# A transformer layer's last stage: the order of TensorE's transposes among its products

**Profile.** One profiled execution on the slowest core, in us unless ns is written; L12 is line 12 of the kernel. 1 busy time (PEld: TensorE's weight loads), 2 busy tenths in 40 slices (PEclk: granted clock), 3 DMA queues, 4 the chain that ended last, 5 costly groups with the idle time before them and its releaser, 6 DMA issues.

```text
span 3538.0 us, 69114 instructions
## 1 busy us (share of the span) xinstructions
PE 3381.7 (96%) x27752; PEld 1520.3 (43%) x27752; DVE 3217.1 (91%) x3531; ACT 2664.5 (75%) x4946; POOL 761.7 (22%) x871
## 2 busy tenths in 40 slices
PE   7959999999999999999999999999999969999998
PEld 4523333333333333333333333333333336776675
DVE  5758999999999999999999999999999838988887
ACT  5624888888888888888888888888888844444444
POOL 5730111101011001101010110001000016665554
PEclk9966999999999999999999999999999989999999
DMA  5431222222212122111122221122111111211110
GB/s 150 172 116 42 102 93 79 93 93 96 86 72 83 64 78 105 73 56 71 61 87 71 99 83 51 54 77 84 67 70 55 36 52 49 83 44 41 41 35 21
DMA packets 132972, 264.18 MB, mean 75 GB/s; under 512 B 30022, under 2 KB 84518, under 8 KB 114214
## 3 DMA queue, kind: packets, MB, share of 16 engines
q1 hardware_dynamic: 123436, 251.38, 20.7%
q10 hardware_dynamic: 9216, 8.39, 0.7%
HBM read 173.11 MB, written 84.93 MB: 73 GB/s over the span
## 4 chain that ended last, share of the span: by engine, by line
PE 85%; ACT 5%; issue 3%; DVE 3%; DMA 2%; POOL 1%; SPq 0%; ACTq 0%; POOLq 0%; DVEq 0%
PE ps L673 35%; PE ps L726 31%; PE ps L806 8%; PE ps L816 4%; PE ps L646 3%; ACT arena L899 2%; DMA qst<-qk_parts 1%; PE ps L653 1%; PE ps L776 1%; PE ps L713 1%; ACT arena L890 1%; DVE arena L1050 1%; ACT v_all L957 1%; DMA arena<-in_xT 1%; ACT arena L947 0%
## 5 line engine op out<-in xcount | busy, mean ns | idle before, releaser
L1050 DVE TENSOR_REDUCE arena<-ps 128x1 f32<-128x1024 f32 x2048 | 2495.4, 1222 | 60.9 <-PE ps L673 44.7
L899 ACT ACTIVATE arena<-ps 128x512 f32<-128x512 f32 x4096 | 2220.2, 599 | 316.2 <-PE ps L713 231.8
L673 PE MATMUL ps<-kst,qst 48*128 48x512 f32 x4096 | 1518.4, 451 | 15.8 <-DVE arena L1050 14.3
L713 PE MATMUL ps<-qst,kst 51*128 51x512 f32 x4096 | 1491.1, 447 | 0.0
L726 PE MATMUL ps<-arena 128*32 128x256 f32 x16384 | 1309.5, 392 | 20.3 <-ACT arena L890 16.3
L673 PEld LDWEIGHTS ps<-kst,qst 48*128 48x128 f32 x4096 | 613.5, 188 | 873.0 <-DVE arena L1050 702.8
L726 PEld LDWEIGHTS ps<-arena 128*32 128x32 f32 x16384 | 326.3, 108 | 745.0 <-issue 407.1
L713 PEld LDWEIGHTS ps<-qst,kst 51*128 51x128 f32 x4096 | 605.4, 185 | 11.1 <-ACT arena L899 8.2
L1312 POOL TENSOR_TENSOR arena<-arena,ones 128x16 bf16<-128x16 f32 x64 | 14.3, 223 | 2306.2 <-DVE arena L1055 2306.2
L806 PE MATMUL ps<-wgT,arena 128*128 128x352 f32 x512 | 196.6, 466 | 15.6 <-ACT arena L940 15.6
L816 PE MATMUL ps<-wdT,arena 128*128 128x256 f32 (+1 forms) x768 | 181.2, 385 | 17.6 <-ACT arena L947 16.4
(11 more groups left out here) (104 smaller groups left out, 2094.5 us busy)
## 6 DMA issues: line engine op xcount, KB each, us to landing
qk_parts<-arena SPq DMA_DIRECT2D x32, 1024.0 KB, 6.7
kst<-qk_parts SPq DMA_DIRECT2D x128, 256.0 KB
qst<-qk_parts SPq DMA_DIRECT2D x128, 256.0 KB
qk_whole<-arena SPq DMA_DIRECT2D x16, 1024.0 KB, 6.1
arena<-qk_whole SPq DMA_DIRECT2D x16, 1024.0 KB, 5.1
kst<-qk_parts SPq DMA_DIRECT2D x128, 128.0 KB
qst<-qk_parts SPq DMA_DIRECT2D x128, 128.0 KB
att<-arena SPq DMA_DIRECT2D x256, 34.0 KB
```

Of the source, the lines that this page charges most:

```text
L673: mm = nc.tensor.matmul(ps[:, i % S_BANKS, :], q[SROW:SROW + STACK, qt * P:(qt + 1) * P], k[SROW:SROW + STACK, kc * CHUNK:(kc + 1) * CHUNK ...
L713: nc.tensor.matmul(ps[:, bank_of_t(g.c, i), :], kst[g.u % 2][first:first + ROWS, kb * P:(kb + 1) * P], qst[g.u % 2][first:first + ROWS, qb ...
L899: nc.scalar.activation(pt[kb % 2][:, qb * CHUNK:(qb + 1) * CHUNK], ps[:, bank_of_t(g.c, i), :], ACT.Exp).then_inc(p_ready, 1)
L1050: nc.vector.tensor_reduce(mx[g.u % 2][:, i // 2, i % 2:i % 2 + 1], ps[:, bank:bank + 2, :].rearrange("p b t -> p (b t)"), AX.X, ALU.max).t ...
```

**Timings so far.**

| what | before |
|---|---|
| time, median of 3 runs (lowest to highest) | 3533.39 us (3532.14 to 3539.1) |
| the profiled execution: time, span | 3539.83 us, 3538.0 us |
| TensorE matmul busy, whole span | 3381.7 us, 96% |
| VectorE busy, whole span | 3217.1 us, 91% |
| ScalarE busy, whole span | 2664.5 us, 75% |
| GpSimd busy, whole span | 761.7 us, 22% |
| TensorE matmul busy, 3000 to 3100 us | 95.16 us |
| VectorE busy, 3000 to 3100 us | 91.23 us |
| ScalarE busy, 3000 to 3100 us | 45.54 us |
| GpSimd busy, 3000 to 3100 us | 63.02 us |

**Task.**

```python
def fp4_quant_dequant(x):              # per block of 16 along the last dim
    xb = x.reshape(shape[:-1] + (shape[-1] // BLOCK, BLOCK))
    scale = jnp.maximum(jnp.max(jnp.abs(xb), axis=-1, keepdims=True) / 6.0, 1e-12)
    xn = xb / scale
    idx = jnp.searchsorted(_MID, jnp.abs(xn))
    q = _GRID[idx] * jnp.sign(xn) * scale
...
gate = fp4_linear(x, w_gate)           # fp4_linear rounds x and w, then multiplies
y = fp4_linear(x, w_up)                # 256 -> 704
h = jax.nn.silu(gate) * y
return fp4_linear(h, w_down)           # 704 -> 256
...
x = _layernorm(x + attn(x))            # the part above reads this x
x = _layernorm(x + ffn(x))
```

**Change tried.** TensorE's step was: x turned, projection, both halves of gate and up, h turned, down. It becomes: first half of gate and up, h turned, second half, x of the following tile turned, down, projection. ScalarE's list gets the order of that: norm1 and the copy of x go to the end of the step, one tile further ahead, and the copies of h stand between the two silu halves. On VectorE the scaling of h moves behind the rounding of x.

```diff
-            def gate_up(n):
-                pe.wait_ge(xhT_out, n.times(1, 1))
-                for hf in range(2):
-                    wait_after(pe, h_done, n.times(2, hf - 1))
-                    for ct in range(CT):
...
+            def gate_up(n, hf):
+
+                if hf == 0:
+                    pe.wait_ge(xhT_out, n.times(1, 1))
+                wait_after(pe, h_done, n.times(2, hf - 1))
+                for ct in range(CT):
...
-            run_straight(TILES, [(7, xT_tile), (1, proj), (7, gate_up), (9, hT_tile), (9, down)])
+
+            run_straight(TILES, [(7, lambda n: gate_up(n, 0)), (9, hT_tile), (7, lambda n: gate_up(n, 1)),
+                                 (6, xT_tile), (9, down), (0, proj)])
...
-            def silu(n):
-                wait_after(act, h_done, n.times(2, -2))
-                for hf in range(2):
-                    act.wait_ge(gu_psum, n.times(2, hf + 1))
...
+            def silu(n, hf):
+                if hf == 0:
+                    wait_after(act, h_done, n.times(2, -2))
+                act.wait_ge(gu_psum, n.times(2, hf + 1))
...
-                (6, norm1), (14, norm2), (7, xT_out), (14, store_out),
-                (6, steady_x), (8, steady_h), (7, silu), (9, hT_out_of_psum)])
+                (14, norm2), (14, store_out), (6, steady_x), (8, steady_h), (7, lambda n: silu(n, 0)), (9, hT_out_of_psum),
+                (7, lambda n: silu(n, 1)), (5, norm1), (6, xT_out)])
...
-                scale_h(h)
                 powers_x(n)
                 round_x(n)
+                scale_h(h)
                 powers_h(h)
```

More of the change, by code:

```diff
@@ L798, in hT_tile @@
                     mm.then_inc(hT_psum, 1)
-            def gate_up(n):
-                pe.wait_ge(xhT_out, n.times(1, 1))
-                for hf in range(2):
-                    wait_after(pe, h_done, n.times(2, hf - 1))
-                    for ct in range(CT):
[L805 to L808, removed]
+            def gate_up(n, hf):
[3 more added lines that the diff above has]
+                for ct in range(CT):
+                    for w, bank in ((wgT, 2 + 2 * hf), (wuT, 3 + 2 * hf)):
+                        mm = nc.tensor.matmul(ps[:, bank, 0:FH], xhT_r[n.u % 2][:, ct], w[:, ct, hf * FH:(hf + 1) * FH],
+                                              start=(ct == 0), stop=(ct == CT - 1))
+                mm.then_inc(gu_psum, 1)
             def down(n):
@@ L951, in hT_out_of_psum @@
                                      ).then_inc(hT_out, 1)
-            def silu(n):
-                wait_after(act, h_done, n.times(2, -2))
-                for hf in range(2):
-                    act.wait_ge(gu_psum, n.times(2, hf + 1))
-                    nc.scalar.activation(e_r[n.u % 2][:, hf * FH:(hf + 1) * FH], ps[:, 2 + 2 * hf, 0:FH], ACT.Silu
-                                         ).then_inc(e_done, 1)
+            def silu(n, hf):
+                if hf == 0:
+                    wait_after(act, h_done, n.times(2, -2))
+                act.wait_ge(gu_psum, n.times(2, hf + 1))
+                nc.scalar.activation(e_r[n.u % 2][:, hf * FH:(hf + 1) * FH], ps[:, 2 + 2 * hf, 0:FH], ACT.Silu
+                                     ).then_inc(e_done, 1)
             run_straight(TILES, [
-                (6, norm1), (14, norm2), (7, xT_out), (14, store_out),
-                (6, steady_x), (8, steady_h), (7, silu), (9, hT_out_of_psum)])
+                (14, norm2), (14, store_out), (6, steady_x), (8, steady_h), (7, lambda n: silu(n, 0)), (9, hT_out_of_psum),
+                (7, lambda n: silu(n, 1)), (5, norm1), (6, xT_out)])
             for c in range(4):
```

**Effect.** New time over old: 1.0064, so slower.

The changed kernel took 3557.42 us (median of 7 runs, 3552.32 to 3570.7) against 3536.08 us before (7 runs). The ratio is 1.0064, 95% interval 1.0049 to 1.0079: slower by some 21 us, where the forecast was 3536 us. The profiled execution has a span of 3552.8 us.

A forecast was written before the change was run, and what follows sets the result against it. The prediction took TensorE to set the pace in the last stage, busy 95 of 100 us. Its stops came to 2.47 against 2.33 us per four tiles, about +2 us in all, hence 3536 us, range 3518 to 3551 us.

The forecast's parts named there:

- the forecast's sum: TensorE's stops in the last stage, per four tiles: 1.87 + 0.6 = 2.47 us after, against 2.33 us before, +0.14 us.
- The first: TensorE ahead of down: the 0.26 us wait per tile for the copies of h goes, covered by gate and up's second half.
- The second: TensorE ahead of gate and up, one step in four: the stop for the copy of x grows from 1.29 to 1.87 us.
- The third: TensorE ahead of x's transposes, step behind the norms': new 0.6 us stop, as copies of h wait for steady_h.
- the balance of about +2 us: Whole last stage: the +0.14 us per four tiles adds up to about +2 us, forecast as no change.
- The slower way that was named: Copies of h behind steady_h delay x's transposes in a second step of four, 16 times 0.6 us: about 3546 us; slower 0.31.

**Why the prediction was wrong.**

**Main cause.** The forecast was 3536 us, no change; the kernel took 3557.42 us. What made it slower is the moved scaling of h on VectorE, for which the forecast's sum had no term. Moved alone in the kernel before, it took 3556.26 us (ratio 1.0054); put back in the changed kernel, with all the rest changed, 3537.66 us (ratio 1.0007, with 1.0 inside the interval). The forecast had VectorE as 88 to 91% busy, let TensorE set the pace, and left the move out, as if the same list in another order took the same time. The list is the same, its time is not:

- The powers of h grew from 0.52 to 0.93 us. Behind the rounding of x they start while GpSimd's subtract for x runs: in one step of the changed kernel 0.61 us into that subtract, and they end 0.38 us after it. With GpSimd held until they were done they took 0.527 us again, in both kernels. In the kernel before with the moved scaling this brought the loss from 0.54% to 0.21%. The Trainium skill, page "SBUF — State Buffer", section "Who interferes with whom", says that VectorE and GpSimd share a pair of ports, that an instruction such as `tensor_scalar` in a two-port mode and a GpSimd instruction hold it one at a time, and that the second to come blocks fully. The trace agrees in the main: beside the last 0.55 us of the subtract the powers got at most some 0.14 us of their 0.52 us done, an estimate from the 0.38 us that were left.
- An independent instruction used to stand behind each scaling and start before the scaling was done. Scaling of x to the next start was 0.34 us and is 0.46; scaling of h to the next was 0.81 and is 0.92. That is 0.23 us more per tile.
- The rounding of h, which used to run beside that subtract, went the other way, from 1.29 to 1.19 us. The three together are some 0.5 us per tile, and VectorE's busy time grew by 2.1 us per four tiles in a later group.

**How it reached the end.** VectorE is not the busiest engine, but one step in four hangs on it from end to end: the last silu product, the norm's chain, norm1, the copy of x, gate and up; and then the powers of h, steady_h, the copies of h. With the scaling moved alone, a later group of four tiles went from 39.26 to 40.16 us, and 0.55 us of that is the longer stop at gate and up (0.76 to 1.31 us), 0.35 us the longer one at down (0.26 to 0.61 us).

**The steps on TensorE and ScalarE.** The forecast's sum had three terms. The first, that the wait of 0.26 us ahead of down goes, held: in the changed kernel down waits for nothing in the body of the stage. The second, that the stop at the norms grows from 1.29 to 1.87 us since h's transposes no longer fill it, ended at 1.85 us with VectorE's old order put back, but from a wrong start. The 1.29 us is the idle time of the weight loads (12.9 us in ten steps); the matmuls themselves stopped for 0.76 us in most groups before, so their stop grew by 1.09 us and not by 0.58 us. The third, a new stop of 0.6 us ahead of x's transposes because the copies of h stand behind steady_h, measured 0.58 us there. By the matmuls' stops alone such a group loses 0.63 us (2.43 against 1.80 us). It still came out at 39.15 against 39.26 us, since TensorE's busy time fell from 37.47 to 36.73 us, for which the sum had no term either; down, for one, takes 2.76 instead of 2.83 us where it follows without a stop. And three groups at a granted clock of 0.96 took 40.1 to 40.5 us. So that the balance of about +2 us agrees with the 3537.66 against 3535.37 us of that run is in part luck. In the changed kernel itself the two stops are 2.34 us and 1.23 us, and in the earlier part of the stage there is another of 0.44 us.

**The slower way that was named** had the copies of h late in a second step of each group, for 3546 us. The 0.44 us stop is just that, but only in four earlier groups, and the larger share came through the norm's stop. Its cause was VectorE's list and not the place of the copies alone: with VectorE's old order back, one of these four groups has such a second stop, of 0.14 us, and the others have none (two of them at a granted clock of 0.96).

**The first part of the stage, and what stays open.** The loss is larger there: a group is 41.14 us, and right behind that part 40.35 us, both at a granted clock of 1.00. GpSimd has one more job in that part, a multiplication of 128x512, twice in each of four groups. In the changed kernel one of the two starts just ahead of a short VectorE instruction, a `tensor_scalar` of 128x60 in the scales (L1143), which then takes 1.26 us; without that job it takes 0.19 us:

```profile
3090.61 1.27 POOL L1308 TENSOR_TENSOR arena<-arena 128x512 f32<-128x512 f32 x1
3090.67 1.26 DVE L1143 TENSOR_SCALAR arena<-arena 128x60 f32<-128x60 f32 x1
...
3131.81 0.19 DVE L1143 TENSOR_SCALAR arena<-arena 128x60 f32<-128x60 f32 x1
```

The stop of 0.44 us comes in that step, in all four groups. With the scaling moved and GpSimd held behind the powers, 0.21% remained. In that trace 13 groups are 4.0 us longer than before, and the four of the first part make 3.3 us of it: there the same job makes the powers of x take 1.24 instead of 0.29 us. No run moved that job, so its share is read from the traces and not shown by experiment; nor was the lost overlap behind the scalings run by itself.

**What to carry to other kernels.**

Moving an instruction on an engine that isn't the busiest is not free by its count or its busy time: look at which instruction of another engine it will then run beside, and at what used to fill the gap behind its producer (the second is read from the traces here, and was not run by itself). Where a chain of small steps comes round once in a few tiles, an engine at 90% sets the pace there: some 0.5 us more per tile on VectorE lengthened four tiles by 0.90 us here. When a change has several parts, price each line of the diff, also the one described as made to match.

**What the runs showed of the hardware.**

- One instruction of VectorE (128x704, 32-bit, one input) took 0.52 us beside ScalarE and TensorE and 0.93 us when GpSimd was running on SBUF as it started. It goes the other way as well: GpSimd's subtract of 128x256 took 0.81 us on average before, and 1.34 us when it was made to start beside VectorE's rounding of h. VectorE's reduction of 128x704 shows none of this: it took 0.87 us inside the 1.27 us of GpSimd's multiplication of 128x512, and 0.88 us on average.
- After a stop of 3.83 us TensorE's down products took 4.44 us instead of 2.76 us, at a granted clock of 0.84 over the step; after the stops of 0.76 us in the kernel before, the clock stays at 1.00. After the same 2.34 us the changed kernel shows both, a group at 1.00 and a group at 0.96. The half clock is that of 1.2 GHz instead of 2.4 GHz, and the page "TensorE: Matmul & The Clock Gate" of the Trainium skill (Part 1) puts it down to a gate that follows how busy TensorE has been. What the slower clock cost differed. With VectorE's old order put back, after the same stop of 1.85 us, a group at 0.96 took 40.08 us against 39.15 us at 1.00. In the changed kernel, after the same 2.34 us, it was 40.72 against 40.35 us: there the stop ahead of x's transposes, 1.23 us at a clock of 1.00, was gone in the group at 0.96.
